# Aggregating gathered neighbour rows one step later, with four row buffers instead of two

## The diff under test

PE aggregates and projects tile i-1 in step i instead of tile i, and everything behind the aggregation moves one step later on every engine, so that the last stage is five steps behind the search instead of four. `near`, `idx` and `flags` get four buffers instead of two, `mean_diag` two instead of one. The 8 gathers of a tile signal two semaphores instead of eight. The loads of `x` and of `xn` are separated. ACT copies the projection (`z_sb`) behind `xf_t` instead of ahead of `row`. The three tiles' second search, the expert stage and all arithmetic stay.

```diff
-        near = tsb("near", [P, 2, NBR, D])
-        idx = [tsb(f"idx{s}", [P, NBR], u32) for s in range(2)]
+        near = tsb("near", [P, 4, NBR, D])
+        idx = [tsb(f"idx{s}", [P, NBR], u32) for s in range(4)]
...
-        LAG = 4
+        LAG = 5
...
 # SyncE
             def x_load(i):
                 if i.at_least(4):
                     sp.wait_ge(x_read, i.n - 3)
+                    apart(sp)
+                sp.dma_start(x_sb[:, i.slot(4), :], x[bass.ds(i.n * P, P), :]).then_inc(x_in[i.slot(4)], 16)
+
+            def xn_load(i):
+                if i.at_least(4):
                     sp.wait_ge(sums_done, i.n - 3)
                     apart(sp)
-                sp.dma_start(x_sb[:, i.slot(4), :], x[bass.ds(i.n * P, P), :]).then_inc(x_in[i.slot(4)], 16)
                 sp.dma_start(xn_sb[:, i.slot(4), :], xn_d[bass.ds(i.n * P, P), :]).then_inc(xn_in[i.slot(4)], 16)
...
 # GpSimd
                     for k in range(NBR):
-                        gather(near[:, i.slot(2), k, :], idx[i.slot(2)][:, k:k + 1], near_in[i.slot(2)][k])
-                        if k == 2 and valid(2):
-                            second_root(i.back(2))
+                        gather(near[:, i.slot(4), k, :], idx[i.slot(4)][:, k:k + 1], near_in[i.slot(4)][k // 4])
+                        if k == 2 and valid(3):
+                            second_root(i.back(3))
...
 # ScalarE
             def zero_near(i):
-                if i.at_least(2):
-                    act.wait_ge(sums_done, i.n - 1)
+                if i.at_least(4):
+                    act.wait_ge(sums_done, i.n - 3)
...
                 if valid(-1):
                     zero_near(i.back(-1))
-                if valid(1):
-                    t = i.back(1)
-                    act.wait_ge(proj_done, t.n + 1)
-                    if t.at_least(1):
-                        act.wait_ge(z_read, t.n)
-                    act.activation(z_sb[:, :], ps_z[:, :], ACT.Copy).then_inc(z_copied, 1)
-                if valid(2):
-                    t = i.back(2)
+                if valid(3):
+                    t = i.back(3)
                     act.wait_ge(shift_done, t.n + 1)
...
                     act.activation(xf_t[:, :, :], ps_xf, ACT.Copy).then_inc(xft_copied, 1)
-                if valid(3):
-                    t = i.back(3)
+                if valid(2):
+                    t = i.back(2)
+                    act.wait_ge(proj_done, t.n + 1)
+                    if t.at_least(1):
+                        act.wait_ge(z_read, t.n)
+                    act.activation(z_sb[:, :], ps_z[:, :], ACT.Copy).then_inc(z_copied, 1)
+                if valid(4):
+                    t = i.back(4)
                     act.wait_ge(ht_done, t.n + 1)
...
 # VectorE
-                if valid(2) or valid(3):
-                    graph_layer_and_route(i.back(2) if valid(2) else None, i.back(3) if valid(3) else None)
+                if valid(3) or valid(4):
+                    graph_layer_and_route(i.back(3) if valid(3) else None, i.back(4) if valid(4) else None)
+                if valid(4):
+                    gate_hidden(i.back(4))
+                if valid(5):
+                    add_shared(i.back(5))
                 if valid(3):
-                    gate_hidden(i.back(3))
-                if valid(4):
-                    add_shared(i.back(4))
-                if valid(2):
-                    row_shift(i.back(2))
+                    row_shift(i.back(3))
...
 # TensorE
-                if valid(0):
-
-                    t = i
-                    s, s4 = t.slot(2), t.slot(4)
+                if valid(1):
+
+                    t = i.back(1)
+                    s4 = t.slot(4)
                     pe.wait_ge(xn_in[s4], 16 * (t.round(4) + 1))
...
-                            if h == 0:
-                                pe.wait_ge(near_in[s][k], 16 * (t.round(2) + 1))
-                            last = pe.matmul(ps_sums[:, DC + h, :], lhsT=near[:, s, k, h * P:(h + 1) * P],
-                                             rhs=mean_diag[:, :], start=(k == 0), stop=(k == NBR - 1))
+                            if h == 0 and k % 4 == 0:
+                                pe.wait_ge(near_in[s4][k // 4], 64 * (t.round(4) + 1))
+                            last = pe.matmul(ps_sums[:, DC + h, :], lhsT=near[:, s4, k, h * P:(h + 1) * P],
+                                             rhs=mean_diag[:, t.slot(2), :], start=(k == 0), stop=(k == NBR - 1))
```

More of the change, by code:

```diff
@@ L168, in graph_moe_kernel @@
         full = tsb("full", [P, ROUNDS], bf16)
-        flags = tsb("flags", [1, 2, ROUNDS], i32)
+        flags = tsb("flags", [1, 4, ROUNDS], i32)
         count = tsb("count", [P, 1])
@@ L176, in graph_moe_kernel @@
         any_nb = tsb("any_nb", [P, 4, 1])
-        mean_diag = tsb("mean_diag", [P, P])
+        mean_diag = tsb("mean_diag", [P, 2, P])
         z_sb = tsb("z_sb", [P, 2 * D])
@@ L276, in graph_moe_kernel @@
         more_taken = sem("more_taken")
-        near_in = [[sem(f"near_in{s}_{k}") for k in range(NBR)] for s in range(2)]
+        near_in = [[sem(f"near_in{s}_{half}") for half in range(2)] for s in range(4)]
         more_in = [sem(f"more_in{k}") for k in range(NBR)]
@@ L415, in x_load @@
                     sp.wait_ge(x_read, i.n - 3)
+                    apart(sp)
+                sp.dma_start(x_sb[:, i.slot(4), :], x[bass.ds(i.n * P, P), :]).then_inc(x_in[i.slot(4)], 16)
+            def xn_load(i):
+                if i.at_least(4):
                     sp.wait_ge(sums_done, i.n - 3)
                     apart(sp)
-                sp.dma_start(x_sb[:, i.slot(4), :], x[bass.ds(i.n * P, P), :]).then_inc(x_in[i.slot(4)], 16)
                 sp.dma_start(xn_sb[:, i.slot(4), :], xn_d[bass.ds(i.n * P, P), :]).then_inc(xn_in[i.slot(4)], 16)
-            x_load(Tile(0, 0))
+            xn_load(Tile(0, 0))
             adj_load(Tile(0, 2))
@@ L427, in step @@
                 if valid(-1):
-                    x_load(i.back(-1))
-                if valid(3):
-                    t = i.back(3)
+                    xn_load(i.back(-1))
+                if valid(0):
+                    x_load(i)
+                if valid(4):
+                    t = i.back(4)
                     sp.wait_ge(ranks_copied, t.n + 1)
@@ L439, in step @@
                       .then_inc(row_out[t.slot(4)], 16)
-                if valid(4):
-                    t = i.back(4)
+                if valid(5):
+                    t = i.back(5)
                     sp.wait_ge(base_done, t.n + 1)
@@ L544, in gather_more @@
                 for k in range(NBR):
-                    gather(near[:, t.slot(2), k, :], idx_more[:, k:k + 1], more_in[k], ALU.add)
+                    gather(near[:, t.slot(4), k, :], idx_more[:, k:k + 1], more_in[k], ALU.add)
                 for k in range(NBR):
@@ L555, in step @@
                     apart(pool)
-                    some = pool.value_load(flags[0:1, t.slot(2), 0:1], min_val=0, max_val=P)
+                    some = pool.value_load(flags[0:1, t.slot(4), 0:1], min_val=0, max_val=P)
                     with pool.If(some > 0):
-                        for k in range(NBR):
-                            pool.wait_ge(near_in[t.slot(2)][k], 16 * (t.round(2) + 1))
+                        for half in range(2):
+                            pool.wait_ge(near_in[t.slot(4)][half], 64 * (t.round(4) + 1))
                         gather_more(t)
-                        again = pool.value_load(flags[0:1, t.slot(2), 1:2], min_val=0, max_val=P)
+                        again = pool.value_load(flags[0:1, t.slot(4), 1:2], min_val=0, max_val=P)
                         with pool.If(again > 0):
                             with pool.Fori(1, ROUNDS) as r:
-                                again = pool.value_load(flags[0:1, t.slot(2), bass.ds(r, 1)], min_val=0, max_val=P)
+                                again = pool.value_load(flags[0:1, t.slot(4), bass.ds(r, 1)], min_val=0, max_val=P)
                                 with pool.If(again > 0):
@@ L572, in step @@
                     for k in range(NBR):
-                        gather(near[:, i.slot(2), k, :], idx[i.slot(2)][:, k:k + 1], near_in[i.slot(2)][k])
-                        if k == 2 and valid(2):
-                            second_root(i.back(2))
-                elif valid(2):
-                    second_root(i.back(2))
+                        gather(near[:, i.slot(4), k, :], idx[i.slot(4)][:, k:k + 1], near_in[i.slot(4)][k // 4])
+                        if k == 2 and valid(3):
+                            second_root(i.back(3))
+                elif valid(3):
+                    second_root(i.back(3))
             run_steps(pool, STEPS, NT, LAG, step)
@@ L642, in zero_near @@
             def zero_near(i):
-                if i.at_least(2):
-                    act.wait_ge(sums_done, i.n - 1)
-                act.activation(near[:, i.slot(2), :, :].rearrange("p k d -> p (k d)"),
+                if i.at_least(4):
```

(46 more changed lines are left out.)

## What the kernel has to compute

```python
# graph layer, on xn = layernorm(x)
keep = (A > 0) & (cumsum(A > 0, axis=1) <= 64)
nb_mean = keep @ xn / max(keep.sum(1), 1)
x = x + leaky_relu(xn @ W_line.T + b_line) + where(cnt > 0, leaky_relu(nb_mean @ W_nb.T + b_nb), 0)
# experts, on xf = layernorm(x): 64 experts, top 8, capacity 512
scores = xf @ gate_w.T + adaptive_bias
topw, topi = top_k(softmax(scores), 8);  topw = topw / (topw.sum(-1) + 1e-8)
out = sum over the chosen experts of topw * ((silu(buf @ w1) * (buf @ w3)) @ w2)
shared = (silu(xf @ ws1) * (xf @ ws3)) @ ws2
x = x + out + shared
```

## Where the time went without the edit

| | before |
|---|---|
| median of 3 runs | 2474.62 us |
| the profiled execution's own time | 2470.32 us |
| span of the profile | 2468.6 us |
| PE, DVE, ACT, POOL busy, share of the span | 85%, 73%, 61%, 54% |
| the chain that ended last: PE, DVE, issue, DMA, POOL, ACT | 61%, 11%, 11%, 7%, 5%, 4% |
| DVE search `idx` (L893), 64 times | 556.4 us, mean 8694 ns |
| PE aggregation (L1246), 2048 times | 270.1 us, idle before it 153.0 us |
| POOL gathers `near` (L523), 512 times | 526.7 us, mean 1029 ns |

### Profiler output for the unedited kernel

The page is one execution under the profiler, slowest core; times in us unless marked ns, Lnnn a source line. Parts: engine busy times, 40 slices in busy tenths (PEclk is TensorE's granted clock), DMA queues, the critical chain, the costliest instruction groups (busy, mean ns, idle before and its releaser), DMA issues.

```text
span 2468.6 us, 39490 instructions
## 1 busy us (share of the span) xinstructions
PE 2086.8 (85%) x11841; PEld 1684.4 (68%) x11841; DVE 1793.8 (73%) x3458; ACT 1507.2 (61%) x1989; POOL 1343.2 (54%) x1195
## 2 busy tenths in 40 slices
PE   0389848886588298898969999999999999999997
PEld 0266536654366166666638888888888888888886
DVE  5599958889498778999737676666766666666663
ACT  5688648875577377878525555555555555555553
POOL 0365445544455355555524666766566556565664
PEclk9999969999799699999979999999999999999998
DMA  8988738876488467888335666666666656666663
GB/s 347 375 322 328 292 130 313 328 294 245 164 316 328 165 232 296 318 324 321 112 130 136 160 150 161 154 160 153 148 161 150 158 146 154 155 157 150 158 152 35
DMA packets 239549, 523.24 MB, mean 212 GB/s; under 512 B 56230, under 2 KB 158055, under 8 KB 204508
## 3 DMA queue, kind: packets, MB, share of 16 engines
q1 hardware_dynamic: 162060, 428.09, 46.5%
q0 software_dynamic: 77184, 92.56, 20.3%
q10 hardware_dynamic: 80, 0.02, 0.0%
HBM read 510.74 MB, written 63.06 MB: 232 GB/s over the span
## 4 chain that ended last, share of the span: by engine, by line
PE 61%; DVE 11%; issue 11%; DMA 7%; POOL 5%; ACT 4%; POOLq 1%; DVEq 1%; SPq 0%; ACTq 0%
PE bank L1300 15%; PE bank L1302 14%; PE bank L1301 14%; DVE idx L893 7%; DMA near<-xn_d,idx 5%; PE bank L1246 5%; POOL near L523 4%; PE bank L1228 3%; PE bank L1256 2%; PE bank L1335 2%; ACT sign_sb L652 2%; PE bank L1268 2%; DVE idx_more L922 1%; DVE sign_sb L915 1%; DMA near<-xn_d,idx_more 1%
## 5 line engine op out<-in xcount | busy, mean ns | idle before, releaser
L523 POOL DMA_INDIRECT near<-xn_d,idx x512 | 526.7, 1029 | 518.1 <-issue 246.4
L893 DVE FIND_INDEX8 idx<-ones,sign_sb 128x8 uint32<-128x8200 bf16 x64 | 556.4, 8694 | 0.0
L652 ACT ACTIVATE sign_sb<-adj_sb,minus_half 128x8192 bf16<-128x8192 int32 x64 | 455.3, 7114 | 89.8 <-DVEq L942 85.4
L597 POOL DMA_INDIRECT gathered<-rows_d,slot_ids x256 | 290.0, 1133 | 390.0 <-DVE slot_ids L1095 280.4
L617 POOL DMA_INDIRECT out<-y_sb,add_ids x256 | 433.1, 1692 | 107.4 <-issue 86.1
L733 ACT ACTIVATE silu<-bank 128x512 f32<-128x512 f32 x256 | 151.9, 594 | 452.8 <-PE bank L1302 452.8
L1300 PE MATMUL bank<-slots_high,w_high 128*128 128x512 f32 x1024 | 406.9, 397 | 11.3 <-issue 9.4
L1302 PE MATMUL bank<-slots_high,w_low 128*128 128x512 f32 x1024 | 400.7, 391 | 0.0
L1301 PE MATMUL bank<-slots_low,w_high 128*128 128x512 f32 x1024 | 400.1, 391 | 0.0
L1246 PE MATMUL bank<-mean_diag,near 128*128 128x128 f32 x2048 | 270.1, 287 | 153.0 <-POOLq L567 122.5
L1114 DVE TENSOR_TENSOR eh_sb<-silu,bank 128x512 f32<-128x512 f32 x256 | 175.4, 685 | 269.1 <-ACT silu L733 269.1
(11 more groups left out here) (141 smaller groups left out, 3402.7 us busy)
## 6 DMA issues: line engine op xcount, KB each, us to landing
adj_sb<-in_adj SPq DMA_DIRECT2D x256, 1024.0 KB
w_sb<-in_w SPq DMA_DIRECT2D x192, 512.0 KB, 4.0
rows_d<-row SPq DMA_DIRECT2D x64, 160.0 KB
sign_sb<-in_x SPq DMA_DIRECT2D x8, 1024.0 KB, 8.1
xn_d<-adj_sb SPq DMA_DIRECT2D x8, 1024.0 KB, 7.9
x_sb<-in_x SPq DMA_DIRECT2D x64, 128.0 KB
xn_sb<-xn_d SPq DMA_DIRECT2D x64, 128.0 KB
near<-xn_d,idx POOLq DMA_INDIRECT x512, 6.2
```

What stands on the lines that cost most here:

```text
L523: pool.indirect_dma_start(out=out_ap, out_offset=None, in_=xn_d, in_offset=bass.IndirectOffsetOnAxis(idx_ap, 0), bounds_check=T - 1, oob_i ...
L597: pool.indirect_dma_start(out=gathered[s][:, q, :], out_offset=None, in_=rows_d, in_offset=bass.IndirectOffsetOnAxis(slot_ids[t.slot(4)][: ...
L652: act.activation(sign_sb[:, i.slot(2), 0:T], adj_sb[:, i.slot(2), :], ACT.Sign, bias=minus_half[:, :], scale=1.0, accum_out=sign_sum[:, i. ...
L893: dve.max_index(idx[s][:, :], ones8[:, :], sign_sb[:, s, :]).then_inc(idx_ready, 1)
```

## Measured

The kernel now needs 1.6% less time.

The changed kernel takes 2430.91 us (median of 4 runs, 2429.64 to 2438.03) against 2471.74 us of the kernel before (4 runs): ratio 0.9841, 95% interval 0.9822 to 0.9860. It is faster by 41 us; 82 us were forecast.

A forecast was written before the change was run, and what follows sets the result against it. The prediction took a two-step loop of search, gathers, aggregation and base as the bound, VectorE next at about 14.6 us per step. Gains of 50 + 39 - 7 = 82 us gave 2393 us, range 2350 to 2440.

The forecast's parts named there:

- The old loop: Token stage: two steps take 31.23 us from one VectorE search to the search two steps later, through gathers, aggregation and base.
- The wait for `e_sb` goes because ScalarE copies the projection later: VectorE's 0.63 us wait per step should go, as ScalarE copies row without first waiting for the projection.
- 0.85 us from each undisturbed step, 50 us: Token stage: some 58 steps without a second search each shorten by 0.85 us, 50 us in all.
- VectorE's own work as the next limit: Once the loop is cut, VectorE bounds the step: 15.6 us less waits for e_sb and base, about 14.6 us.
- 13 us saved in each of the three steps with a second search, 39 us: Each cost about 38 us; the stall behind the extra gathers fits mostly into new slack, saving 13 us each.
- the 24 us that it let stand: Steps with a second search: VectorE's extra scans and part of its wait for the delayed sign stay, about 24 us.
- 7 us for one more drain step: End of the token stage: one more drain step costs about 7 us, taken off the gain.
- The feared other side, that the adjacency loads stretch: Adjacency loads, at DMA share 0.81, stretch as steps shorten; nothing gained, one extra 15 us step makes it 2490 us.

## Afterwards

### Why the prediction was right about the direction and wrong by half

The main cause of the gain is that VectorE's last addition of a step (`base`) no longer waits for an aggregation whose gathers were issued after the search just before, and that, with ScalarE's copy of the projection moved behind `xf_t`, VectorE waits less for `e_sb`. In the undisturbed steps (the 57 without a second search, behind the first three), which hold 32.1 us of the gain, these two waits fell from 48.8 to 10.9 us, and the median step from 15.45 to 14.81 us. The main cause of the missing half is that VectorE then waits for `rstd`, the reciprocal root of layernorm, which GpSimd makes behind gathers: 75.9 us in 49 places, of which 51.5 us in the three steps with a second search, where `base` had waited 56.6 us before.

Against the forecast of 82 us, 34 us are missing in the three steps with a second search and 18 us in the undisturbed ones; 9.7 us at the start of the token stage and 1.5 us of the drain came in addition.

- **The old loop is cut: right.** The prediction read a loop of two steps from search to search, through the gathers and the aggregation. In the trace after the change this loop is gone; TensorE's idle time ahead of the aggregation fell from 153.0 us to 0.4 us.
- **The wait for `e_sb` goes because ScalarE copies the projection later: right, but only together with the rest.** With the copy put back ahead of `row` the changed kernel took 2453.4 us instead of 2430.9, and the wait for `e_sb` stood in 31 places instead of 9. The move of the copy alone, on the kernel before, gained nothing (2468.9 against 2470.0 us): the wait for `e_sb` fell from 42.9 to 14.0 us, and the wait of `base` rose from 76.5 to 102.2 us.
- **0.85 us from each undisturbed step, 50 us: too much.** The 57 steps gained 32.1 us, 0.56 each. The two waits that were to go, for `e_sb` and of `base`, did add up to 48.8 us there; 10.9 us of them stayed, and 24.4 us of waits for `rstd` came in. The prediction took VectorE's own work as the next limit, and didn't follow the input of its `shift`. `rstd` is made behind the third gather, and search, three gathers, `rstd` and `shift` form a closed loop of 14.8 us per step. With `rstd` made behind the second gather the median step is 14.29 us and the kernel takes 2392.8 us, 38 us less. VectorE's floor was thus even lower than the 14.6 us that the prediction took as its limit. That this run lands on the forecast 2393 us is chance: its three steps with a second search still take about 54.5 us each.
- **13 us saved in each of the three steps with a second search, 39 us: this step failed.** They saved 5.1 us together. Each had taken about 42 us more than an undisturbed step (the prediction read 38), and the 24 us that it let stand, for two scans and the delayed sign, did stay. TensorE no longer waits for the extra gathers, and `base` starts without a wait, but `shift`, the next instruction, waits 17 us each time, since GpSimd makes `rstd` behind the eight extra gathers, 7 us for their landing and three gathers of the next tile. With `rstd` issued in between the extra gathers these steps fell from about 56 to 39 us, yet the steps behind them grew by 10 to 12 us each, because GpSimd was still late with the next tiles' gathers, and the kernel took 2414.4 us, 16.5 us less. The stall was GpSimd's backlog, not TensorE's alone, and a buffer for TensorE doesn't shorten it.
- **7 us for one more drain step: about right**, 5.5 us from the last search to the end. Not in the sum were 9.7 us at the start, where the third search had waited 6.6 us for one of two `idx` buffers, which was kept until the aggregation of its tile; with four it does not.
- **The feared other side, that the adjacency loads stretch, didn't come.** The DMA share rose from 0.81 to 0.91 in the same window, and ScalarE waited for adjacency 6.9 us in all. With `rstd` behind the second gather, at steps of 14.3 us, the share reached 0.96.

How little the three steps could give stood in the trace before. There, too, GpSimd makes `rstd` behind the eight extra gathers, their landing and three gathers more. In the first of these steps it was done at 348.25 us, and `shift` began at 350.01 us behind `base`: 1.8 us was all that an earlier `base` could give, 2.7 and 1.9 us in the other two. The steps shortened by 1.7, 2.2 and 1.1 us. The kernel before (start us, us, engine, line, instruction, idle before and its releaser):

```profile
347.68 0.57 POOL L537 TENSOR_TENSOR rstd<-root_sb,minus_half 128x1 f32<-128x1 f32 x1 [0.17 <-POOL root_sb L532]
...
349.67 0.42 DVE L1041 TENSOR_TENSOR base<-bank,x 128x256 f32<-128x256 f32 x1 [18.34 <-PE bank L1256]
350.01 0.15 DVE L1023 SCALAR_TENSOR_TENSOR shift<-mv,rstd 128x1 f32<-128x1 f32 x1
```

The extra gathers add into `near` as they land. The Trainium skill says, in "DMA: Bandwidth & Descriptors", section "SWDGE vs HWDGE vs iDMA", that a DMA which accumulates per element can be issued from GpSimd only. The trace agrees as far as it goes: all 24 extra gathers are on GpSimd, about 1.55 us each against 1.0 us for a plain one. By that rule `rstd` can be moved away from them, but not they from GpSimd.

What was not tried: both moves of `rstd` together, and `rstd` on another engine.

### What to carry to other kernels

When a wait at the end of an in-order engine's step is removed, look at the operands of the instructions right behind it: one that came in time only because the engine was held up becomes the next thing waited for. Its price stands in no wait of the old profile; it is read from the time at which its producer finished it there: here 1.8 us ahead of the instruction that used it, behind a stall of 18.34 us. A small instruction that others wait for should stand ahead of bulk issues in its engine's program, here one 1.3 us gather earlier for 38 us. More buffers helped the consumer of late data here; they didn't help where the engine that issues the transfers was itself behind.

### What was not expected

In each of the four places where the loop over eight unrolled steps goes back, VectorE stands idle with no releaser in the profile, for 6.2 to 7.2 us in the kernel before and about 5.5 us in the kernel after; such a step takes 20.5 to 23.2 us without a second search. VectorE's timeline there, in the kernel after:

```profile
470.20 0.15 DVE L890 TENSOR_SCALAR count<-sign_sum 128x1 f32<-128x1 f32 x1 [5.45 <-issue]
```

TensorE was slow after its long waits. In the step with a second search, behind a wait of 24.65 us, the first half of the projection took 2.08 us; in an undisturbed step it took 1.13 us. The granted clock from 311 to 316 us is 0.50 of full speed, the level of 1.2 GHz; from 700 to 715 us, in undisturbed steps, it is 1.00, that of 2.4 GHz. VectorE was held by `rstd` there until 330 us, so this isn't what set the step. TensorE's timeline in the kernel after:

```profile
311.22 0.79 PE L1271 MATMUL bank<-bias_pair,ones_pair 2*128 2x512 f32 x1 [24.65 <-ACT sums_t L682]
311.94 2.08 PE L1274 MATMUL bank<-w_line_sb,sums_t 128*128 128x256 f32 x4
```
